# Reordering the key and h chains of a two-layer linear-attention kernel on one core

**Profiler page.** The page is one execution under the profiler, slowest core; times in us unless marked ns, Lnnn a source line. Parts: engine busy times, 40 slices in busy tenths (PEclk is TensorE's granted clock), DMA queues, the critical chain, the costliest instruction groups (busy, mean ns, idle before and its releaser), DMA issues.

```text
span 907.1 us, 13792 instructions
## 1 busy us (share of the span) xinstructions
PE 822.0 (91%) x4871; PEld 424.2 (47%) x4871; DVE 703.4 (78%) x1410; ACT 514.4 (57%) x997; POOL 428.5 (47%) x418
## 2 busy tenths in 40 slices
PE   4995998899897998999999898989989898989987
PEld 2434444354453544545454544545454454536443
DVE  5987678568696786989886887868687886868976
ACT  4663774664456665777675665555564545551431
POOL 2251684525536555657473654344254444443240
PEclk9998899999899999999999998999999999999998
DMA  9588386745565656867495838567474847557451
GB/s 319 217 161 262 73 161 181 138 94 161 110 174 115 94 158 133 207 136 184 86 179 113 155 109 152 159 121 170 94 169 111 141 138 140 128 100 157 70 116 70
DMA packets 291093, 130.53 MB, mean 144 GB/s; under 512 B 261296, under 2 KB 261680, under 8 KB 291024
## 3 DMA queue, kind: packets, MB, share of 16 engines
q1 hardware_dynamic: 288000, 124.87, 60.5%
q10 hardware_dynamic: 3024, 4.78, 1.5%
HBM read 47.74 MB, written 16.88 MB: 71 GB/s over the span
## 4 chain that ended last, share of the span: by engine, by line
PE 64%; DVE 16%; issue 10%; ACT 6%; DMA 2%; SPq 1%; POOL 0%; DVEq 0%; ACTq 0%
PE ring L493 56%; PE att_ps L493 6%; DVE sb_kt_or_y L1024 2%; ACT sb_k_or_qt L1306 2%; DVE sb_row_peak L782 1%; DVE sb_kt_or_y L1018 1%; DMA sb_w_stage<-in_L_cond_Wk 1%; DVE sb_k_or_qt L930 1%; DVE sb_kt_or_y L1029 1%; ACT sb_kq_hi L1314 1%; DVE sb_w_lo L849 1%; DVE sb_y_stats L1006 1%; DVE sb_q_sum L983 1%; DVE ring L1002 1%; ACT sb_htok L1340 1%
## 5 line engine op out<-in xcount | busy, mean ns | idle before, releaser
L493 PE MATMUL ring<-sb_w_hi,sb_xt_parts 128*128 128x512 f16 x1024 | 316.4, 386 | 0.2 <-ACT sb_v_or_q L1363 0.2
L493 PE MATMUL ring<-sb_w_lo,sb_xt_parts 128*128 128x512 f16 x512 | 197.8, 386 | 0.0
L493 PEld LDWEIGHTS ring<-sb_w_hi,sb_xt_parts 128*128 128x128 f16 x1024 | 102.4, 100 | 131.4 <-issue 15.5
L493 PE MATMUL ring<-sb_w_hi,sb_ht_parts 128*128 128x512 f16 x512 | 158.0, 383 | 1.9 <-DVE sb_v_parts L940 1.9
L493 PE MATMUL ring<-sb_xt_parts,sb_w_hi 128*128 128x512 f16 x512 | 154.9, 385 | 0.0
L1533 POOL TENSOR_TENSOR sb_htok<-sb_kt_or_y,sb_htok 128x512 f16<-128x512 f32 x60 | 75.6, 1260 | 94.4 <-ACT sb_htok L1340 93.4
L1524 POOL TENSOR_TENSOR sb_x<-sb_x,sb_bias_o 128x512 f32<-128x512 f32 x64 | 79.1, 1270 | 81.9 <-DVE sb_k_or_qt L930 76.9
L1363 ACT ACTIVATE sb_v_or_q<-ring,sb_ln_one 128x512 f32<-128x512 f32 x64 | 43.9, 686 | 107.5 <-DVE ring L965 107.5
L1549 POOL TENSOR_TENSOR sb_tanh<-sb_v_or_q,sb_kq_hi 128x512 f16<-128x512 f32 x64 | 73.7, 1161 | 55.5 <-ACT sb_kq_hi L1368 54.5
L493 PE MATMUL ring<-sb_xt_parts,sb_w_lo 128*128 128x512 f16 x256 | 98.0, 383 | 0.0
L493 PE MATMUL ring<-sb_w_lo,sb_ht_parts 128*128 128x512 f16 x256 | 97.9, 383 | 0.0
(11 more groups left out here) (214 smaller groups left out, 1513.3 us busy)
## 6 DMA issues: line engine op xcount, KB each, us to landing
out<-sb_x SPq DMA_DIRECT2D x14, 1024.0 KB, 4.5
sb_rows_now<-film_rows SPq DMA_DIRECT2D x16, 512.0 KB, 4.7
sb_x<-out SPq DMA_DIRECT2D x8, 1024.0 KB, 5.4
sb_x<-in_x SPq DMA_DIRECT2D x7, 1024.0 KB, 5.4
sb_mask_add<-mask_terms SPq DMA_DIRECT2D x15, 256.0 KB, 5.7
sb_w_stage<-in_L_cond_Wk SPq DMA_DIRECT2D x2, 1024.0 KB, 9.3
sb_w_hi<-in_L_cond_W_emb SPq DMA_DIRECT2D x1, 1536.0 KB, 12.7
sb_w_lo<-in_L_cond_W_emb SPq DMA_DIRECT2D x1, 1536.0 KB, 13.5
```

The costliest lines, as they stand in the source:

```text
L493: last = nc.tensor.matmul(out, lhs, rhs, start=(n == 0), stop=(n == len(pairs) - 1))
```

**Starting point.**

| what | before |
|---|---|
| median time | 903.98 us |
| the profiled execution's own time | 908.92 us |
| its span | 907.1 us |
| mean granted TensorE clock | 0.96 |
| PE busy | 822.0 us (91%) |
| VectorE (DVE) busy | 703.4 us (78%) |
| ScalarE (ACT) busy | 514.4 us (57%) |
| GpSimd (POOL) busy | 428.5 us (47%) |
| chain that ended last, PE | 64% |
| chain that ended last, DVE | 16% |
| the same, issue | 10% |

**Computes.**

```python
xn = layernorm(x)
q = softmax(xn @ Wq + bq, over the features of a head)
k = softmax(xn @ Wk + bk with masked tokens at -1e6 or -inf, over the tokens)
v = (xn @ Wv + bv), masked tokens 0
att = einsum(k, v)            # per head, features x features
y = einsum(q, att)
scale, shift = split(silu(emb) @ W_emb + b_emb)        # one row per batch ("film")
h = layernorm(y) * (1 + scale) + shift
x = x + silu(h) @ W_out + b_out
```

**Patch.**

- In units 1 to LAST all four key tiles are masked and their shift computed before most of the h chain on VectorE; on ScalarE the four exponentials follow the first tanh, and the high keys are written before any high h. The low keys follow before the last two gates.
- y and h of all units but LAST live in ht_f32, the space that h's transposes are written to. The queue then turns k first, and h when all of its low parts are written.
- Unit 0: the query weight is scaled and split by ScalarE and GpSimd instead of VectorE; the key products are reordered; attention is split; the output weight is prepared in unit 0, not in unit 1.
- Layer 1's film products go behind query tiles 0 and 1 of unit 2, their turning into the output, the table into unit 3's first key tile. Shift products go behind query tile 0 and their sums behind query tile 2.
- GpSimd adds the output bias to x after the low attention.

```diff
+        def y_of(u):
+            return kt_or_y if u == LAST else ht_f32
...
             def turn_h / turn_k (sync)
+                sp.wait_ge(h_lo_ready, 4 * u)
                 turn(ht_hi..., flat_h[0], h_hi_ready, 4 * u, ht_hi_ready)
...
-                else:
-                    sp.wait_ge(h_lo_ready, 4 * u)
...
+                turn_k(u)
                 turn_h(u)
-                turn_k(u)
...
             # TensorE, unit 0
+                first_keys(with_k)
+                project_keys(0, (2, 3), with_k)
+                pe.wait_ge(q0_ready, 1)
+                project_tokens("Q", 0, Q_, xt_hi, xt_lo, between=with_q)
                 pe.wait_ge(w_ready[0], 8)
                 project_tokens("V", 0, V_, xt_hi, xt_lo, between=with_v)
                 turn_table(0)
+                first_attention()
+                pe.wait_ge(table_copied, 2)
+                sum_w(0, O_)
                 attend(0)
...
             # TensorE, step(u)
                 def with_k(i):
-                    if u == 1 and i == 0:
-                        pe.wait_ge(table_copied, 2)
-                        sum_w(0, O_)
+                    if u == 3 and i == 0:
+                        turn_table(1)
+                def with_q(i):
+                    if u == 2 and i < 2:
+                        film_product(1, i)
+                    if shifted is not None and i == 0:
                         pe.wait_ge(h_ready, 4 * u)
                         shift_parts(1, shifted)
+                    elif shifted is not None and i == 2:
                         shift_sums(1, shifted)
+                def with_o(i):
                     if u == 2 and i == 0:
                         turn_film(1)
+                    elif u == 2 and i == 3:
                         bound_film(1)
...
             # VectorE
             def keys_beside_h(u):
                 masked_keys(u, 0)
+                masked_keys(u, 1)
                 affine(u - 1, 0)
+                masked_keys(u, 2)
+                masked_keys(u, 3)
+                key_shift(u)
                 affine(u - 1, 1)
                 gate(u - 1, 0)
                 affine(u - 1, 2)
+                affine(u - 1, 3)
+                key_sums(u)
                 gate(u - 1, 1)
+                for i in range(C):
+                    low_keys(u, i)
                 gate(u - 1, 2)
                 gate(u - 1, 3)
...
                 attended_all(u)
+                if u == 2:
+                    film_scales(1)
...
             # ScalarE
             def h_beside_keys(u):
                 tanh_of(u - 1, 0)
+                for i in range(C):
+                    exponent_of_keys(u, i)
                 tanh_of(u - 1, 1)
+                high_keys(u)
                 high_h(u - 1, 0)
                 tanh_of(u - 1, 2)
                 high_h(u - 1, 1)
                 tanh_of(u - 1, 3)
                 high_h(u - 1, 2)
                 high_h(u - 1, 3)
...
             # GpSimd, step(u)
-                add_bias(u)
                 low_queries(u)
                 low_attention(u)
+                add_bias(u)
```

More of the change, by code:

```diff
@@ L488, in take_bank, with product @@
                 return bank(name, i, unit)
-            def product(out, pairs, ahead=lambda n: None):
+            def product(out, pairs):
                 for n, (lhs, rhs) in enumerate(pairs):
-                    ahead(n)
                     last = nc.tensor.matmul(out, lhs, rhs, start=(n == 0), stop=(n == len(pairs) - 1))
@@ L497, in split_pairs, with first_keys, project_keys @@
                 return [p for c in range(C) for p in ((lhs_hi(c), rhs_hi(c)), (lhs_hi(c), rhs_lo(c)), (lhs_lo(c), rhs_hi(c)))]
-            def project_keys(u, between=lambda i: None):
+            def first_keys(between):
+                hi, lo = w_hi[0][K_], w_lo[0][K_]
+                outs = []
+                for i in range(2):
+                    outs.append(take_bank("K", i, 0).rearrange("p (t m) -> p t m", t=T))
+                    for c in range(C):
+                        if i == 0:
+                            pe.wait_ge(w_hi_ready, c + 1)
+                            pe.wait_ge(x0_hi_ready, T)
+                        nc.tensor.matmul(outs[i], hi[:, c, i * P:i * P + P], xt_hi[:, :, c, :], start=(c == 0), stop=False)
+                shift_parts(0, Q_)
+                pe.wait_ge(x0_lo_ready, T)
+                for i in range(2):
+                    f = slice(i * P, i * P + P)
+                    for c in range(C):
+                        nc.tensor.matmul(outs[i], hi[:, c, f], xt_lo[:, :, c, :], start=False, stop=False)
+                    for c in range(C):
+                        if i == 0:
+                            pe.wait_ge(w_ready[0], c + 1)
+                        last = nc.tensor.matmul(outs[i], lo[:, c, f], xt_hi[:, :, c, :], start=False, stop=(c == C - 1))
+                    last.then_inc(done["K"], 1)
+                    between(i)
+            def project_keys(u, tiles=range(C), between=lambda i: None):
                 hi, lo = w_hi[layer_of(u)][K_], w_lo[layer_of(u)][K_]
[L502 to L506, removed]
+                for i in tiles:
                     f = slice(i * P, i * P + P)
@@ L600, in attention, with first_attention @@
                 last.then_inc(att_summed, 1)
+            def first_attention():
+                pe.wait_ge(kt_hi_ready, 16)
+                pe.wait_ge(kt_lo_ready, 16)
+                for tiles in (range(T - 1), (T - 1,)):
+                    pe.wait_ge(v_lo_ready, tiles[-1] + 1)
+                    for c in range(C):
+                        f = slice(c * P, c * P + P)
+                        for t in tiles:
+                            pairs = ((tile(kt_hi, c, t), v_hi[:, t, f]), (tile(kt_hi, c, t), v_lo[:, t, f]), (tile(kt_lo, c, t), v_hi[:, t, f]))
+                            for n, (lhs, rhs) in enumerate(pairs):
+                                last = nc.tensor.matmul(att_ps[:, c, :], lhs, rhs, start=(c == t == n == 0), stop=(c == C - 1 and t == T - 1 and n == 2))
+                last.then_inc(att_summed, 1)
             def attend(u, between=lambda t: None):
@@ L970, in mask_attention @@
                 dve.wait_ge(att_summed, u + 1)
+                if u == 0:
+                    for c in range(C):
+                        nc.vector.tensor_tensor(att[:, c, :], att_ps[:, c, :], blocks[:, 0, :], ALU.mult).then_inc(att_ready, 1)
+                    return
                 if layer:
@@ L1017, in centre @@
                 dve.wait_ge(rows_loaded, 16 * (unit + 1))
-                nc.vector.scalar_tensor_tensor(out=kt_or_y[:, t, :], in0=bank("Y", t, unit), scalar=y_mean_var[:, t, 0:1],
+                nc.vector.scalar_tensor_tensor(out=y_of(unit)[:, t, :], in0=bank("Y", t, unit), scalar=y_mean_var[:, t, 0:1],
                                                in1=rows_now[:, 0, :], op0=ALU.subtract, op1=ALU.mult).then_inc(y_scaled, 1)
@@ L1023, in affine @@
                 dve.wait_ge(y_rstd_ready, 2 * unit + 1 + (t if unit == LAST else t // 2))
-                nc.vector.scalar_tensor_tensor(out=kt_or_y[:, t, :], in0=kt_or_y[:, t, :], scalar=y_rstd[:, t:t + 1],
+                nc.vector.scalar_tensor_tensor(out=y_of(unit)[:, t, :], in0=y_of(unit)[:, t, :], scalar=y_rstd[:, t:t + 1],
                                                in1=rows_now[:, 1, :], op0=ALU.mult, op1=ALU.add).then_inc(z_ready, 1)
@@ L1028, in gate @@
                 dve.wait_ge(tanh_ready, 4 * unit + t + 1)
-                nc.vector.scalar_tensor_tensor(out=kt_or_y[:, t, :], in0=tanh_at(unit, t), scalar=1.0, in1=kt_or_y[:, t, :],
+                nc.vector.scalar_tensor_tensor(out=y_of(unit)[:, t, :], in0=tanh_at(unit, t), scalar=1.0, in1=y_of(unit)[:, t, :],
                                                op0=ALU.add, op1=ALU.mult).then_inc(h_ready, 1)
@@ L1062, in first_unit @@
                 masked_keys(0, 0)
+                find_scale(0, Q_)
+                masked_keys(0, 1)
+                find_peak(0, V_)
                 fold(0, K_)
                 fold(0, Q_)
[L1065 to L1068, removed]
+                masked_keys(0, 2)
                 find_scale(0, V_)
+                masked_keys(0, 3)
+                key_shift(0)
                 dve.wait_ge(emb_loaded, 16)
@@ L1102, in step @@
                 keys_beside_h(u)
[L1103 to L1113, removed]
+                for t in range(T):
+                    values(u, t)
                 for t in range(T):
                     queries(u, t)
[L1116 to L1119, removed]
+                    if PREP <= u < PREP + 3 and t == 2:
+                        fold(1, prepares)
                 mask_attention(u)
@@ L1125, in step @@
                     residual(u - 1, t)
+                    if u == 2 and t == 0:
+                        gather_film(1)
                     if prepares is not None and t == 2:
@@ L1131, in step @@
                 attended_all(u)
+                if u == 2:
+                    film_scales(1)
```

(65 more changed lines are left out.)

128 lines of the change are left out of this document (53 added, 75 removed).

**After the run.** New time over old: 0.9264, so faster.

The kernel takes 837.06 us after the change (median of 4 runs, 836.06 to 837.29), against 903.98 us (901.34 to 904.02): a ratio of 0.9264 with a 95% interval of 0.9246 to 0.9283. That is 67 us less, where 45 were forecast.

A forecast was written before the change was run, and what follows sets the result against it. The prediction took TensorE to bound the kernel, waiting for the key chain. Its terms, 29 + 12 + 8 - 5 = 44 us saved, gave about 860 us; it predicted 859 us, range 838 to 880.

The forecast's parts named there:

- the low keys some 10 us earlier: Low keys' transpose, 657.53 us before: with keys first and the same instruction lengths, estimated some 10 us earlier.
- the pauses before attention: Attention in 8 units: waits of 20.9 us and slow matmuls of 8 x 1.7 go, 34.5 us; 29 us taken.
- the shift products and the table: Layer 0's shift products gain 12 us with some clock; the layer 1 table's new wait costs about 5.
- the output weight's sum: Start of unit 1: its 5.1 us wait goes as it moves ahead of attend; 8 us with its clock.
- unit 0: Counted as even: VectorE sheds a split, but GpSimd does it more slowly.
- the 5.5 us held back: Attention's waits: 29 us taken of 34.5, as transposes of h, q and second-half tokens may land just when wanted.
- behind h, on VectorE, on ScalarE and in the shared buffer: Why the low keys' transpose goes out 16 us after the key shift: keys stand behind h in these places.
- h's, q's and the tokens' transposes landing just in time: h's queue behind the keys'; with units some 4 us shorter, q's and second-half tokens' land just when wanted.
- the fear: Transposes may land late; strongest slower case: output waits for h in all 14 middle units, about 912 us; slower 0.05.
- sums behind query tile 2: Layer 0's shift products: this place leaves ScalarE's copy time, so most of 11 us of waits goes; 12 with clock.
- the table's new wait: Layer 1 table, turned behind unit 3's first key tile, scaled only after unit 2's attended tiles: about 5 us lost.

**Why the prediction was partly right and where it was wrong.**

**The main cause.** The kernel became 67 us faster mainly because each unit's keys are now finished and turned ahead of the rest of the work on h, with a buffer for h that lets the queue turn them first. With order and space of the keys put back together, and all other moves kept, it took 892.8 us on a chip where the kernel before took 905.0 and the changed one would, by its ratio, take 838: some 54 of the 67 us. The prediction named this cause; its direction was right, its total too small (859 us, range 838 to 880). It also estimated the low keys some 10 us earlier, and that held: their transpose goes out 36.4 us behind the start of the previous unit's attention, where it went out 47.0 us behind it.

**The steps that failed.** The prediction added up 29 us for the pauses before attention, 7 for the shift products and the table, 8 for the output weight's sum and nothing for unit 0. The same stretches of the two traces became 32.7, 14.7, 8.0 and 8.7 us shorter, and units 6 and 7 and the end, which it did not count, 7.5 in addition. That is 71.6 against 44. So the terms that failed are unit 0, put at nothing, the shift products, put at half of what they brought, and layer 0's last units and the end, left out; the pauses account for 3.7 us of the gap. These are the two profiled executions; the one before ran 4.9 us over its median, and in which stretch is not known.

**The wait before attention and the clock behind it.** The prediction took 29 us, of at most 34.5 from 8 waits. There were seven real ones (2.8 to 3.5 us; the eighth was 0.2 us), and the seven units up to attention(14) became 32.7 us shorter, 51.4 to 46.8 us for a unit in the middle. Its own sum with seven waits, 20.7 + 7 x 1.7 = 32.6, would have met it: the mis-sized part is the 5.5 us held back. TensorE has no pause in these units now. In the unit looked at, the attention matmuls' median went from 311 to 219 ns, at a granted clock of 1.00 (2.4 GHz) instead of 0.61. That 0.61 is a mean over both levels; behind the longest of the pauses, 3.45 us, attention ran at 0.50 (1.2 GHz) for the whole 4.4 us. The Trainium skill, "TensorE: Matmul & The Clock Gate", section "Part 1: The HAM clock gate", says that an idle array's clock is halved, 2.4 to 1.2 GHz, and that activity restores it. The trace agrees in kind: these are matmuls of one shape, behind a pause of some 2.8 us and behind none.

**What the keys stood behind.** The prediction said: behind h, on VectorE, on ScalarE and in the shared buffer. The buffer did not hold them while the old order stood: with the order alone put back the kernel took 891.5 us, as much as with both. On VectorE they stood behind value tiles too. With the order put back, VectorE is done with h's gates and then idle for 3.85 and 3.31 us ahead of two value tiles, with the key sums and the low keys behind them. The new order moves the low keys ahead of both. Whether it would have been enough to move them ahead of the value tiles alone was not tried, so which of the two is worth the 54 us stays open.

**What was to come in its place.** The forecast held back 5.5 us for h's, q's and the tokens' transposes landing just in time. None of them made TensorE wait in these units; attention has 10.4 us behind the low keys' issue where it had 4.45. But the fear was not idle: with the space alone put back, the four transposes go out back to back, the output waits 1.8 to 3.0 us for h in each of units 6 to 14, and the kernel takes 878.6 us. So the new order without the space is worth some 14 us, the space without the order next to nothing, and only both together the 54.

**The shift products (right in kind, half the size).** Layer 1's three shift products each wait for h's last gate on VectorE, as they are written to the PSUM bank that holds h's tanh; ScalarE copies them out, and their sums wait for that copy. The prediction said that sums behind query tile 2 give the copy time, 12 us, less 5 for the table's new wait, net 7. Measured between attention(2) and attention(5): 14.7 us net, with the table's wait at 5.9 us, near the forecast. The reason held: with the new places and the old order of keys and h, no wait for the copy is left and the stretch is 11.0 us shorter than before, all one-off moves in it taken together. What the prediction left out is the product's own wait for the gate, three times 1.3 us before. It matters more once keys go first, because the gates then end later: with only the places put back the kernel took 863.1 us, and TensorE waited 5.8 us three times ahead of the product, and 0.3 us at most for the copy. The rest of the difference between 7 and 14.7 us was not taken apart.

**Unit 0 (a term put at nothing).** It was counted as even, as VectorE sheds a split that GpSimd does more slowly. GpSimd is slower (4.54 us for four against 2.74), but attention(0) came 8.7 us earlier. Put back alone, VectorE's split cost 1.6 us up to that point in the trace. GpSimd's bias adds, moved away from 34.7 us, were not in the forecast at all; put back alone they cost 3.6 us there. Three small VectorE instructions beside them take 0.55 to 1.33 us instead of 0.16 to 0.18, TensorE waits 2.0 us for what VectorE does next, and runs at a granted clock of 0.71 behind that wait. The other 3.5 us of unit 0 (8.7 less 1.6 and 3.6, if the two add) were not tried by themselves, and 1.0 of them lies in the part whose length varies by 1.5 us from trace to trace. Nor does unit 0's gain reach the end in full: with the adds early, attention(1) came as early as without, and neither of the two moves shows in the kernel's time.

**Unit 1 (the size met by luck).** The forecast gave 8 us for the output weight's sum, which had waited 5.1 us. From attention(0) to attention(2) 8.0 us were saved, but with two new waits of 4.7 and 5.8 us that were not foreseen, and with others gone that it had not priced (2.9 us ahead of unit 1's attended tiles, 2.3 us in unit 2's film rows). The first new wait is partly the bias adds now ahead of the next tokens' means (2.2 us is left with them early), the second is h's transposes, for which the chain of waits has 11.3 us of transfer where a layer 1 unit's take 4.6. Loads of 1536 and 512 KB on ScalarE's queue are under way in that time; whether they slow the transposes was not tried.

**What to carry to other kernels.**

When TensorE waits before one product, follow that operand's whole chain: engine order, buffer and queue place may each hold it, and freeing only one may bring nothing (here the buffer) or move the wait to the next consumer (here, with the order alone, from attention to the output). Look at what really stands ahead of it on the engine, too: here it was tiles of a third chain as much as those of the one that was moved. After such a reordering, look again at everything that shares a bank with the chain that was put second, and price one-off work by where it stands, not by how long it takes. An engine that is off the path is not free to use either: four GpSimd adds beside a few tiny VectorE instructions put attention(0) back by 3.6 us, and a split of 2.7 us of VectorE's own work put back alone by 1.6.

**What the runs showed of the hardware.**

Some small VectorE instructions are held up while GpSimd adds run: a 128x4 tensor_tensor took 1.19 us instead of 0.16 and a 128x64 multiply 1.33 instead of 0.18, beside adds of 128x512. The Trainium skill, "SBUF — State Buffer", section "Who interferes with whom", names the mechanism: VectorE and GpSimd share a pair of ports, held for a whole instruction, and two inputs in SBUF are enough to need it. The trace agrees for the instruction that took 1.19 us, which has two such inputs, and its length is about that of one GpSimd add (4.96 us for four).

A pause of TensorE can cost more than itself, and its length alone does not say whether it does. In the kernel with the space put back, pauses of 2.91 and 2.99 us were followed by 4.4 us at 0.69 and 0.67 of the clock, but pauses of 2.92 and 2.94 us by 4.4 us at 1.00, as were those of 1.8 to 2.6 us. With the bias adds early, a pause of 2.0 us was followed by 5.94 us at 0.71. With the shift places put back, the three pauses of 5.8 us were followed by 6.0 us at 0.72, 0.62 and 0.66.

The transposes of 128x2048 f16 land 4.2 to 4.8 us after their issue in a layer 1 unit of the changed kernel, and each holds the queue for 1.7 to 2.3 us in the unit shown, up to 2.8 in the kernel with the space put back. So the place in the queue, and not only the moment at which the data is ready, decides when its reader can start: with the space put back, the last low part of h was written at 626.3 us, and h's transposes went out at 631.44, behind the keys'.
